# Attention and quantized linear layer: score banks in PSUM split two and three instead of three and two

## The chip, the cores and the metric

One core of one Trainium2 chip. The time is device microseconds of one execution, median of three runs.

## What is computed

The input is `x` of shape (8, 512, 128), float32. One layer: attention with 16 heads of width 8, rotary embedding on queries and keys, causal softmax, output projection, residual and layer norm; then a linear layer whose input and weights are rounded to an FP6 grid in blocks of 32, residual and layer norm again. Cut to what matters here:

```python
q, k, v = proj(x, wq, bq), proj(x, wk, bk), proj(x, wv, bv)   # (8, 16, 512, 8)
q, k = rope(q), rope(k)
att = softmax(where(causal, q @ k.T / sqrt(8), -1e10))
x = layernorm(x + (att @ v) @ wp.T + bp)
x = layernorm(x + fp6_blocks(x) @ fp6_blocks(w).T + b)
```

## The kernel before, in words

A batch has 16 heads in four groups of four. For each group the scores are made twice on TensorE, in bfloat16 with queries and keys split into three parts. The first time (`score_unit`, L507) queries stand on the partitions; a unit of scores fills one PSUM bank of 512 columns, a matmul of a mask is added (L536), and VectorE takes row maxima from it (`row_maxima`, L836, reductions at L842). A group has ten units: units 0 to 3 are one reduction of 512, units 4 to 7 are a row block of 384 and one of 128 columns (two matmuls, two reductions), units 8 and 9 are two row blocks of 256 (two matmuls, one reduction). `split_maxima` (L855) splits the maxima, `turn_max` (L580) turns them on TensorE, ScalarE copies them (`max_rows`) and SyncE sends them into the stacked queries, so that the second time the scores come out of the matmul with the maximum subtracted. That second time (`softmax_bank`, L539) keys stand on the partitions, again ten banks a group; ScalarE takes the exponential of each (`exponentials`, L713, at L718) into `prob`. GpSimd clears the masked half (`mask`, L1064), and TensorE multiplies with the values (`value_part`, L559) into `val_ps`. ScalarE copies that to `y_raw` (`copy_y`, L721), TensorE turns it (`turn_y`, L588), VectorE divides by the sums (`norm_y`, L869).

PSUM has eight banks: three for maxima (`max_ps`), two for exponentials (`exp_ps`), one for values, two for everything else (`misc_ps`). Each set is used as a ring. A unit of scores waits until the reduction of the unit that had its bank is done (semaphore `max_done`): `max_bank` (L306) goes round three banks over the 20 units of two groups and starts again at the first, so that this unit is mostly three back, two back for the first two units of an even group and five back for the third. A bank of exponentials waits for the one two back (`exp_done`, L546).

The order of work on each engine is written out by hand. After a prelude (projections of batches 0 and 1, the scores of groups 0 and 1 of batch 0 for the maxima, L622 to L626) the loop `body(b, par)` goes over four groups `g` and ten slots `k`. In each slot TensorE issues a score unit `k` of the group two ahead (for g = 2 and 3 that is group 0 and 1 of the next batch), then bank `k` of the exponentials of group `g`, then at k = 0, 2, 6 a part of the value product of the group before, and then what the table `MISC` has at this slot: at k = 3 (4 in group 2) turned maxima, at k = 9 (all groups) `turn_y`, in groups 0 and 1 the projections of the batch two ahead, the output projection and the linear layer, in group 3 at k = 8 `turn_xd`, which turns the dequantized rows. `ACT_AT`, `DVE_AT` and `POOL_AT` do the same for the other engines: in group 2 ScalarE has four parts of a layer norm at k = 0 to 3 (L735), the half ulp at k = 6 (`half_ulp`, L729, which waits for GpSimd's quotient at L461) and the y copy after the exponential of k = 7; VectorE has the block scales at k = 4 and, at k = 9, `binades` (L926 and L929, which wait for GpSimd's L473) ahead of group 3's maxima. In group 3 GpSimd has the mask of banks 2 and 3, a subtraction and `dequantize` (L467) one behind the other. Batches 6 and 7 have no batch two ahead and lack the projections; batch 7 has no scores for maxima in groups 2 and 3.

Of the kernel before, what the change touches and what calls it, by code (L numbers as in the profile page):

```python
# [31 lines left out]
ACT = mybir.ActivationFunctionType  # L32
X = mybir.AxisListType.X

P = 128
# [15 lines left out]
def build_layer(nc, x, xT_in, proj_wT, ffn_w, bias_cols, bias_rows, tables, out):  # L51
    B, T, C = x.shape
# [4 lines left out]
    SLOTS = 10  # L57
# [8 lines left out]
    with ExitStack() as ctx:  # L66
        def sb(name, shape, dt=F32):
            return ctx.enter_context(nc.sbuf_tensor(name, shape, dt))

        def ps(name, shape):  # L70
            return ctx.enter_context(nc.psum_tensor(name, shape, F32))

        def sem(name):
            return ctx.enter_context(nc.semaphore(name))
# [30 lines left out]
        prob = [sb(f"prob{i}", [P, SLOTS, T]) for i in range(2)]  # L105
# [21 lines left out]
        x2 = sb("x2", [P, NT, P])  # L127


        max_ps = [ps(f"max_ps{i}", [P, T]) for i in range(3)]  # L130
        exp_ps = [ps(f"exp_ps{i}", [P, T]) for i in range(2)]
        val_ps = ps("val_ps", [P, T])
        misc_ps = [ps(f"misc{i}", [P, T]) for i in range(2)]

# [37 lines left out]
        exp_done = sem("exp_done")  # L172
# [70 lines left out]
        def is_at(b, *ns):  # L243
            return b in ns
# [61 lines left out]
        def max_bank(g, u):  # L306


            m = SLOTS * (g % 2) + u
            before = [j for j in range(m - 2 * SLOTS, m) if (j % (2 * SLOTS)) % 3 == m % 3][-1]  # L310
            return max_ps[m % 3], m - before

        def head(g, c):

            return 2 * g + c // 2, c % 2
# [169 lines left out]
        def _(pe):  # L485
# [21 lines left out]
            def score_unit(b, g, u, par):  # L507

                n = SLOTS * NG * b + SLOTS * g + u
                bank, ago = max_bank(g, u)  # L510
                if u == 0 and g == 0 and is_at(b, 1):
                    pe.wait_ge(ones_in[1], 16 * 2)
# [26 lines left out]
            def softmax_bank(b, g, k, par):  # L539

                n = NG * SLOTS * b + SLOTS * g + k
                if k == 0:
                    pe.wait_ge(maxrow_in, 32 * (NG * b + g + 1))
                if not (is_at(b, 0) and g == 0 and k < 2):
                    pe.wait_ge(exp_done, n - 1)
                if k < 4:  # L546
                    parts = [(k, 0, 0)]
                elif k < 8:
                    parts = [(k - 4, 3, 0), (k - 4, 1, P)]
                else:  # L550
                    parts = [(2 * (k - 8), 2, 0), (2 * (k - 8) + 1, 2, 2 * P)]
                for c, j, at in parts:
                    p, s = head(g, c)
                    last = nc.tensor.matmul(exp_ps[k % 2][:, at:at + T - j * P],  # L554
                                            ks[par][:, s, p, j * P:(j + 1) * P],
                                            qs[par][:, p, j * P:T], start=True, stop=True)
                last.then_inc(exp_full, 1)
# [70 lines left out]
            def body(b, par):  # L628
# [3 lines left out]
                for g in range(NG):  # L632
                    for k in range(SLOTS):
                        if g < 2:
                            score_unit(b, g + 2, k, par)
                        elif not is_at(b, B - 1):
                            score_unit(b + 1, g - 2, k, 1 - par)
                        softmax_bank(b, g, k, par)
                        if k in VALUES_AT and not (first and g == 0):
                            for j in VALUES_AT[k]:  # L640
# [38 lines left out]
        def _(act):  # L679
# [33 lines left out]
            def exponentials(b, g, k):  # L713
                n = NG * SLOTS * b + SLOTS * g + k
                act.wait_ge(exp_full, n + 1)
                if k == 0 and not (is_at(b, 0) and g < 2):
                    act.wait_ge(val_full, NG * b + g - 1)
                nc.scalar.activation(prob[g % 2][:, k, :], exp_ps[k % 2][:, :], ACT.Exp,  # L718
                                     scale=EXP_SCALE).then_inc(exp_done, 1)

            def copy_y(b, g):  # L721
# [38 lines left out]
            def body(b, par):  # L760
                order = dict(misc_order(b))
                for g in range(NG):
                    for k in range(SLOTS):
                        exponentials(b, g, k)
                        if order.get((g, k)) == "max":
                            if g < NG - 1:
# [49 lines left out]
        def _(dve):  # L816
# [19 lines left out]
            def row_maxima(b, g, u):  # L836
                dve.wait_ge(max_full, SLOTS * NG * b + SLOTS * g + u + 1)
                bank, _ = max_bank(g, u)
                nm = rowmax[:, g % 2, 0, :, 0, :, 0].rearrange("p s (q i) -> p s q i", q=2)

                def reduce(to, scores):
                    return V.tensor_reduce(to, scores, X, ALU.max)  # L842

                if u < 4:
                    p, h = u // 2, u % 2
                    reduce(nm[:, h, p, 3:4], bank[:, :]).then_inc(max_done, 1)
                elif u < 8:
                    p, h = (u - 4) // 2, u % 2
                    reduce(nm[:, h, p, 2:3], bank[:, 0:3 * P])
                    reduce(nm[:, h, p, 0:1], bank[:, 3 * P:T]).then_inc(max_done, 1)  # L850
                else:
                    reduce(nm[:, :, u - 8, 1], bank[:, :].rearrange("p (h w) -> p h w", h=2))\
                        .then_inc(max_done, 1)
# [368 lines left out]
```

## Time and profile before

| | |
|---|---|
| median of 3 runs | 405.53 us |
| lowest, highest | 405.22, 406.51 us |
| the profiled execution's own time | 406.07 us |
| its span, first to last instruction | 404.3 us |
| busy in the span: TensorE, VectorE, ScalarE, GpSimd | 343.8, 320.6, 274.5, 241.1 us |
| mean granted clock of TensorE | 0.950 |

The profile is of one execution. In its rows PE is TensorE's matmuls, PEld its weight loads (which run beside matmuls), DVE VectorE, ACT ScalarE, POOL GpSimd. L with a number is a line of the kernel. A wait_ge on TensorE stands ahead of the weight load, so the start of a weight load is the place to see when a wait ended. The end of a matmul is modelled and includes its way through the array, so that consecutive matmuls overlap in the rows.

### The profile page before, as it was taken

To read this page: it belongs to the slowest core of one execution; us is meant where nothing else is said; L and a number is where in the kernel's file an instruction comes from. 1 tells how busy PE (TensorE), PEld (TensorE's weight loads), DVE (VectorE), ACT (ScalarE), POOL (GpSimd) and SP (SyncE) were. 2 spreads that over 40 slices of the span, in tenths; PEclk is the share of its full clock that TensorE was granted. 3 is DMA by queue.
4 is the path that set the end of the run, shared out by engine and by line. 5 is a ranking of instruction groups with operands and counts; after the bars stand their busy time and mean duration, and the time that the engine had idled before them with its cause. 6 is when DMAs were issued, how large, how long until landed. Compare 5 with 4: busy or idle time off the path is not lost.

```text
span 404.3 us, 8050 instructions
## 1 busy us (share of the span) xinstructions
PE 343.8 (85%) x2785; PEld 183.6 (45%) x2817; DVE 320.6 (79%) x833; ACT 274.5 (68%) x534; POOL 241.1 (60%) x314
## 2 busy tenths in 40 slices
PE   3506899999999999999999999999999999987512
PEld 1103555455345644555455644554456445532301
DVE  2949988878988899889889898889988998852472
ACT  3240588777876887688867887688767776778131
POOL 7057167436784768665884788477854374548421
PEclk9658999999999999999999999999999999999955
DMA  4296522281208420750357031833065000100000
GB/s 172 90 224 181 119 44 81 83 193 19 80 26 190 79 97 11 185 106 2 106 146 148 2 105 63 182 50 106 3 159 106 29 1 2 30 28 27 1 26 28
DMA packets 27109, 33.69 MB, mean 83 GB/s; under 512 B 3136, under 2 KB 24032, under 8 KB 25696
## 3 DMA queue, kind: packets, MB, share of 16 engines
q1 hardware_dynamic: 25420, 31.20, 30.7%
q10 hardware_dynamic: 1648, 1.97, 2.0%
q8 instruction: 23, 0.38, 0.4%
q14 instruction: 18, 0.15, 0.1%
HBM read 17.96 MB, written 14.68 MB: 81 GB/s over the span
## 4 chain that ended last, share of the span: by engine, by line
PE 55%; DVE 14%; POOL 11%; ACT 9%; issue 5%; DMA 3%; POOLq 0%; SPq 0%; ACTq 0%; DVEq 0%
PE val_ps L574 13%; PE max_ps L533 11%; PE exp_ps L554 10%; DVE rowmax L842 7%; PE misc L503 5%; PE misc L489 5%; PE max_ps L536 5%; ACT prob L718 4%; PE misc L496 3%; POOL prob L1077 2%; POOL xq L461 2%; ACT x L735 2%; DMA ks<-k_parts 2%; POOL rot_a L444 2%; POOL rot_b L439 2%
## 5 line engine op out<-in xcount | busy, mean ns | idle before, releaser
L842 DVE TENSOR_REDUCE rowmax<-max_ps 128x1 f32<-128x384 f32 (+2 forms) x448 | 213.5, 528 | 29.8 <-PE max_ps L536 27.4
L718 ACT ACTIVATE prob<-exp_ps 128x512 f32<-128x512 f32 x320 | 185.6, 595 | 66.2 <-PE exp_ps L554 63.6
L1077 POOL TENSOR_SCALAR_AFFINE_SELECT prob<-prob 128x512 f32<-128x512 f32 (+1 forms) x160 | 87.2, 547 | 118.4 <-ACT prob L718 118.0
L554 PE MATMUL exp_ps<-qs,ks 128*128 128x512 bf16 (+2 forms) x510 | 120.8, 300 | 8.1 <-ACT prob L718 6.2
L533 PE MATMUL max_ps<-ks,qs 128*128 128x384 bf16 (+3 forms) x482 | 112.5, 300 | 11.7 <-DMA ks<-k_parts 9.6
L574 PE MATMUL val_ps<-prob,val 128*32 128x512 f32 (+3 forms) x1024 | 88.4, 441 | 0.5 <-issue 0.5
L533 PEld LDWEIGHTS max_ps<-ks,qs 128*128 128x128 bf16 x512 | 44.1, 98 | 87.5 <-issue 51.4
L536 PE MATMUL max_ps<-causal_bf,ident_bf 128*128 128x256 bf16 (+1 forms) x320 | 80.9, 253 | 2.2 <-DVE rowmax L842 0.5
L554 PEld LDWEIGHTS exp_ps<-qs,ks 128*128 128x128 bf16 x512 | 46.0, 98 | 38.8 <-ACT prob L718 21.8
L735 ACT ACTIVATE x<-x,nmr,rstd 128x128 f32<-128x128 f32 x60 | 28.7, 487 | 19.8 <-DVE nmr L903 19.8
L536 PEld LDWEIGHTS max_ps<-causal_bf,ident_bf 128*128 128x128 bf16 x320 | 31.6, 99 | 11.6 <-issue 0.3
L574 PEld LDWEIGHTS val_ps<-prob,val 128*32 128x32 f32 x1024 | 22.3, 108 | 24.1 <-issue 20.6
L692 ACT ACTIVATE rot_b<-misc,bcol 64x512 f32<-64x512 f32 x32 | 21.9, 683 | 10.6 <-PE misc L496 5.0
L444 POOL TENSOR_TENSOR rot_a<-rot_a,rot_b 128x512 f32<-128x512 f32 x14 | 17.8, 1270 | 17.9 <-DVE rot_b L439 17.1
L496 PE MATMUL misc<-xT,wT 128*128 128x512 f32 x32 | 20.1, 722 | 8.7 <-DMA wT<-proj_wT 5.0
L489 PE MATMUL misc<-tab,y_raw 128*128 128x128 f32 x128 | 20.0, 279 | 1.3
L724 ACT ACTIVATE y_raw<-val_ps 128x512 f32<-128x512 f32 x32 | 18.9, 592 | 2.1 <-PE val_ps L574 2.1
L822 DVE SCALAR_TENSOR_TENSOR rot_a<-misc,bcol,tab 128x512 f32<-128x512 f32 x16 | 12.0, 747 | 9.2 <-ACT rot_b L692 9.0
L489 PE MATMUL misc<-tab,rnd 128*128 128x128 f32 x32 | 5.6, 303 | 15.1 <-DVE rnd L467 12.4
L873 DVE RECIPROCAL rden<-misc 128x16 f32<-128x16 f32 x32 | 8.0, 249 | 12.1 <-PE misc L489 12.1
L1091 POOL TENSOR_TENSOR rstd<-vpe,half 128x4 f32<-128x4 f32 x16 | 16.4, 1022 | 1.3
L489 PEld LDWEIGHTS misc<-tab,y_raw 128*128 128x128 f32 x128 | 14.3, 141 | 5.4 <-ACT y_raw L724 5.2
(84 smaller groups left out, 355.1 us busy)
## 6 DMA issues: line engine op xcount, KB each, us to landing
qs<-q_parts SPq DMA_DIRECT2D x14, 384.0 KB
ks<-k_parts SPq DMA_DIRECT2D x14, 384.0 KB, 6.2
q_parts<-part SPq DMA_DIRECT2D x8, 384.0 KB, 2.6
k_parts<-part SPq DMA_DIRECT2D x7, 384.0 KB, 2.6
xT<-xT SPq DMA_DIRECT2D x8, 256.0 KB, 3.2
q_parts<-part SPq DMA_DIRECT2D x8, 256.0 KB, 2.9
x_res<-x SPq DMA_DIRECT2D x8, 256.0 KB, 3.0
y<-x SPq DMA_DIRECT2D x8, 256.0 KB, 2.7
```

Of the source, the lines that this page charges most:

```text
L444: eng.tensor_tensor(rot_a[:, which, :], rot_a[:, which, :], rot_b[:, which, :], ALU.add)\
L489: last = nc.tensor.transpose(use.ps[:, i * P:(i + 1) * P], src(i), ident)
L496: nc.tensor.matmul(use.ps[:, :], wT[:, w, :], xT[par][:, :], start=True, stop=True)\
L533: nc.tensor.matmul(bank[:, at:at + width], qs[par][:, p, i * P:width], ks[par][:, s, p, 0:width], start=at == 0, stop=False, skip_group_ch ...
L536: nc.tensor.matmul(diagonal, ident_bf[:, :], mask, start=False, stop=True, skip_group_check=True).then_inc(max_full, 1)
L554: last = nc.tensor.matmul(exp_ps[k % 2][:, at:at + T - j * P], ks[par][:, s, p, j * P:(j + 1) * P], qs[par][:, p, j * P:T], start=True, st ...
L574: last = nc.tensor.matmul(val_ps[32 * c:32 * c + VW, j * P:T], val[par][:, j, 4 * g + c, :], pr, start=j == 0, stop=j == 2, skip_group_che ...
L692: last = nc.scalar.activation(rot_b[to:to + 64, which, :], use.ps[at:at + 64, :], ACT.Identity, bias=bcol[at:at + 64, which:which + 1])
L718: nc.scalar.activation(prob[g % 2][:, k, :], exp_ps[k % 2][:, :], ACT.Exp, scale=EXP_SCALE).then_inc(exp_done, 1)
L735: one = nc.scalar.activation(h[:, i, :], h[:, i, :], ACT.Identity, bias=nmr[:, which, i:i + 1], scale=rstd[:, which, i:i + 1])
L842: return V.tensor_reduce(to, scores, X, ALU.max)
L1077: G.affine_select(out=at, in_=at, compare_op=ALU.is_ge, fill=0.0, base=0, pattern=pattern, channel_multiplier=-1).then_inc(masked, 1)
```

## The change

`max_ps` has two banks and is gone round by the unit's number in its group, so each unit waits for the reduction of the one two back. `exp_ps` has three banks, gone round by the running number over all batches, and bank n waits for the exponential three back. Nothing else is touched: the same instructions in the same order on each engine.

```diff
--- before.py
+++ after.py
@@ -127,8 +127,8 @@
         x2 = sb("x2", [P, NT, P])
 
 
-        max_ps = [ps(f"max_ps{i}", [P, T]) for i in range(3)]
-        exp_ps = [ps(f"exp_ps{i}", [P, T]) for i in range(2)]
+        max_ps = [ps(f"max_ps{i}", [P, T]) for i in range(2)]
+        exp_ps = [ps(f"exp_ps{i}", [P, T]) for i in range(3)]
         val_ps = ps("val_ps", [P, T])
         misc_ps = [ps(f"misc{i}", [P, T]) for i in range(2)]
 
@@ -306,9 +306,11 @@
         def max_bank(g, u):
 
 
-            m = SLOTS * (g % 2) + u
-            before = [j for j in range(m - 2 * SLOTS, m) if (j % (2 * SLOTS)) % 3 == m % 3][-1]
-            return max_ps[m % 3], m - before
+            return max_ps[u % 2], 2
+
+        def exp_bank(n):
+
+            return exp_ps[n % 3]
 
         def head(g, c):
 
@@ -541,8 +543,8 @@
                 n = NG * SLOTS * b + SLOTS * g + k
                 if k == 0:
                     pe.wait_ge(maxrow_in, 32 * (NG * b + g + 1))
-                if not (is_at(b, 0) and g == 0 and k < 2):
-                    pe.wait_ge(exp_done, n - 1)
+                if not (is_at(b, 0) and g == 0 and k < 3):
+                    pe.wait_ge(exp_done, n - 2)
                 if k < 4:
                     parts = [(k, 0, 0)]
                 elif k < 8:
@@ -551,7 +553,7 @@
                     parts = [(2 * (k - 8), 2, 0), (2 * (k - 8) + 1, 2, 2 * P)]
                 for c, j, at in parts:
                     p, s = head(g, c)
-                    last = nc.tensor.matmul(exp_ps[k % 2][:, at:at + T - j * P],
+                    last = nc.tensor.matmul(exp_bank(n)[:, at:at + T - j * P],
                                             ks[par][:, s, p, j * P:(j + 1) * P],
                                             qs[par][:, p, j * P:T], start=True, stop=True)
                 last.then_inc(exp_full, 1)
@@ -715,7 +717,7 @@
                 act.wait_ge(exp_full, n + 1)
                 if k == 0 and not (is_at(b, 0) and g < 2):
                     act.wait_ge(val_full, NG * b + g - 1)
-                nc.scalar.activation(prob[g % 2][:, k, :], exp_ps[k % 2][:, :], ACT.Exp,
+                nc.scalar.activation(prob[g % 2][:, k, :], exp_bank(n)[:, :], ACT.Exp,
                                      scale=EXP_SCALE).then_inc(exp_done, 1)
 
             def copy_y(b, g):
```

## Rows read from the trace of the kernel before

**Rows 1.** The page: engine slices in tenths (40 over the span) and the largest group.
```profile
PE   3506899999999999999999999999999999987512
...
DVE  2949988878988899889889898889988998852472
...
L842 DVE TENSOR_REDUCE rowmax<-max_ps 128x1 f32<-128x384 f32 (+2 forms) x448 | 213.5, 528 | 29.8 <-PE max_ps L536 27.4
```

**Rows 2.** Waits of TensorE's matmuls, whole span: us in total, times, longest.
```profile
PE exp_ps L554 <- ACT prob L718: 6.2, 12, 1.3
...
PE max_ps L533 <- DVE rowmax L842: 2.0, 8, 0.9
```

**Rows 3.** Windows: length, busy PE, PEld, DVE, ACT, POOL (instructions), clock, DMA share, GB/s.
```profile
144.51:187.98 43.47, 41.77 (x351) 22.72 (x354) 37.96 (x101) 34.18 (x68) 30.70 (x40) 1.00 0.38 93
...
360.00:380.00 20.00, 15.41 (x140) 7.33 (x142) 4.71 (x12) 13.30 (x27) 13.08 (x16) 1.00 0.05 15
```

**Rows 4.** Waits of TensorE's weight loads in 189.9 to 198.9, group 2 of batch 3.
```profile
PEld exp_ps L554 <- ACT prob L718: 2.2, 5, 0.8
```

**Rows 5.** Timeline of the weight loads at the end of that group: start, length, [idle before].
```profile
196.99 0.13 PEld L533 LDWEIGHTS max_ps<-ks,qs 128*128 128x128 bf16 x2
...
198.49 0.42 PEld L489 LDWEIGHTS misc<-tab,y_raw 128*128 128x128 f32 x4 [0.37 <-ACT y_raw L724]
```

**Rows 6.** ScalarE's timeline and the chain that ended last, same place.
```profile
196.84 0.63 ACT L729 ACTIVATE mag<-xq 128x512 f32<-128x512 f32 x1 [0.34 <-POOL xq L461]
...
197.95 0.50 ACT y_raw L724
```

**Rows 7.** Timeline of the first scores (prelude), weight loads and reductions.
```profile
29.66 0.11 PEld L533 LDWEIGHTS max_ps<-ks,qs 128*128 128x128 bf16 x1 [11.11 <-issue]
...
30.42 0.69 DVE L842 TENSOR_REDUCE rowmax<-max_ps 128x1 f32<-128x512 f32 x1 [4.03 <-PE max_ps L536]
...
31.16 0.12 PEld L533 LDWEIGHTS max_ps<-ks,qs 128*128 128x128 bf16 x1 [0.30 <-DVE rowmax L842]
...
31.62 0.68 DVE L842 TENSOR_REDUCE rowmax<-max_ps 128x1 f32<-128x512 f32 x1
```

**Rows 8.** Timeline, group 3 of batch 3: unit 2's weight load, unit 0's reduction.
```profile
200.85 0.10 PEld L533 LDWEIGHTS max_ps<-ks,qs 128*128 128x128 bf16 x1
...
201.59 0.68 DVE L842 TENSOR_REDUCE rowmax<-max_ps 128x1 f32<-128x512 f32 x1
```

**Rows 9.** Timeline, same group: ScalarE, GpSimd, and TensorE's matmuls around slot 8.
```profile
203.12 0.60 ACT L718 ACTIVATE prob<-exp_ps 128x512 f32<-128x512 f32 x1 [0.78 <-PE exp_ps L554]
...
204.94 0.40 POOL L1077 TENSOR_SCALAR_AFFINE_SELECT prob<-prob 128x256 f32<-128x256 f32 x1
...
206.61 0.38 PE L554 MATMUL exp_ps<-qs,ks 128*128 128x256 bf16 x2
207.53 0.66 PE L489 MATMUL misc<-tab,rnd 128*128 128x128 f32 x4 [0.54 <-POOL rnd L467]
```

**Rows 10.** Timeline, group 3 of batch 0: unit 6's load, unit 4's two reductions.
```profile
75.19 0.76 DVE L842 TENSOR_REDUCE rowmax<-max_ps 128x1 f32<-128x384 f32 x2
...
75.60 0.26 PEld L533 LDWEIGHTS max_ps<-ks,qs 128*128 128x128 bf16 x2
```

**Rows 11.** Timeline, batch 4, groups 0 and 1: two loads, two reductions.
```profile
214.16 0.67 DVE L842 TENSOR_REDUCE rowmax<-max_ps 128x1 f32<-128x512 f32 x1
...
214.50 0.26 PEld L533 LDWEIGHTS max_ps<-ks,qs 128*128 128x128 bf16 x2
...
219.97 0.68 DVE L842 TENSOR_REDUCE rowmax<-max_ps 128x2 f32<-128x512 f32 x1
...
220.37 0.10 PEld L533 LDWEIGHTS max_ps<-ks,qs 128*128 128x128 bf16 x1
```

**Rows 12.** Timeline, batch 0, group 1's first unit, and the reduction two units back.
```profile
51.14 0.10 PEld L533 LDWEIGHTS max_ps<-ks,qs 128*128 128x128 bf16 x1
...
51.64 0.68 DVE L842 TENSOR_REDUCE rowmax<-max_ps 128x2 f32<-128x512 f32 x1
```

## The prediction

> **What bounds the kernel now.** I read the page first, for shares and slices [rows 1]. TensorE stands at nine tenths or more in each slice from the sixth on until the tail, VectorE is close behind at eight or nine (its largest group is the row maxima, 448 reductions), so a lead that one has on the other is short. Second, who waits for whom on TensorE [rows 2]: exponentials 6.2 us over the whole run, row maxima 2.0 us. By this view the exponentials' ring is the tight one. Third, the length of one batch as a window [rows 3]: 43.47 us with 37.96 us of VectorE in it. The batches repeat: from batch 2 on, until the projections run out in batch 6, each event stands as long after its like as this window is wide. Below, "group g of batch b" is the stretch of the loop where unit k of the scores two groups ahead is issued and then bank k of the exponentials; all times are of batch 3 and of batch 4's first half unless I say otherwise, and each batch is said to have what these have.
>
> **The bank given to the exponentials.** In group 2 TensorE's weight loads wait five times for ScalarE, 2.2 us together, the longest 0.8 us ahead of bank 9 [rows 4]. A third bank removes these. But right behind bank 9 TensorE turns y, and this has to wait for the copy of y on ScalarE: the turn starts at 198.49 [rows 5]. That copy ends a chain that no exponential bank feeds [rows 6]: ScalarE's half ulp waits for GpSimd's quotient and starts at 196.84, the exponential of bank 7 stands behind it in order, and y is copied from 197.95 on, for 0.50. ScalarE is the late one here, its exponentials were ready. So in group 2 TensorE would get to the turn earlier and stand there: gain 0, as long as that chain is the cover. In the other groups of these batches I find only one more such wait, at bank 6 of group 3; I take 0.1 us for it, below. In the last two groups of batch 7, where no scores are left, some of [rows 2]'s 6.2 us can come back; the turns of y cover group 2 of it again, so I take 0.4 us, between 0 and 3. Bounds for this part: 0 to what a rival below takes.
>
> **The bank taken from the maxima.** Before, unit n waits for the reduction three units back (two for the first two units of every second group, five for the third). After, always for the one two units back. The price at a place is: end of reduction n-2, plus the wake-up, minus the time at which the scores' weights are loaded now. The wake-up is seen in the prelude [rows 7]: the first reduction ends at 30.42 + 0.69 = 31.11, the fourth unit's load is at 31.16, so 0.05. I went through all units like that. Many fall short, but most of these follow one that has already pushed them later, or lie under a cover. Place by place:
>
> (a) *Prelude.* Twenty units are issued without exponentials, VectorE back to back. From load to reduction the first unit needs 29.66 to 30.42 = 0.76 [rows 7]. Third unit after: 31.16 + 0.76 = 31.92; now its reduction starts at 31.62 [rows 7]. That is 0.3 for each two units, for the six or so before TensorE's clock is up: +0.9. After that a unit is quicker and fits into the 0.6 of the reduction between, nearly: 0 for the rest, at most 0.1 a unit.
>
> (b) *Group 3, unit 2.* VectorE is held by its two passes over the binades (they wait for GpSimd) and only then reduces unit 0: 201.59 + 0.68 = 202.27 [rows 8]. TensorE loads unit 2 at 200.85 now, on the third bank [rows 8]. After: 202.32, +1.48. Behind it on TensorE's queue stand exponential bank 2, four value products and everything to the end of the group; ScalarE has slack there and follows. Six places (batches 1 to 6, the last 1.1).
>
> (c) *Given back.* At slot 8 of group 3 TensorE stands until 207.53 for the dequantized rows of GpSimd. The last two matmuls ahead start at 206.61; two take 0.38 as the profile draws them, of which the second's own share is 0.11, so TensorE is through at about 206.83: 0.7 lost [rows 9]. Arriving 1.4 later it doesn't stand. GpSimd comes later too: its mask at 204.94 needs bank 3 of the exponentials, at 203.12 + 0.60 now [rows 9], 1.48 later at 205.2, so 0.3 later than now, and so with the dequantized rows, at 207.8, still ahead of TensorE at 208.2. So -0.7, in batches 1 to 5. Bounds: 0 to 0.7.
>
> (d) *Units 5/6 and 8/9, back to back.* Here TensorE issues a slot faster than VectorE reduces a unit (in two reductions for units 4 to 7), even where VectorE has no lag. Group 3 of batch 0 shows it: unit 6 is loaded at 75.60 while the reductions of unit 4 end at 75.19 + 0.76 = 75.95 [rows 10]. Price 0.40; units 8 and 9 are alike. Where a projection lies between units there is no price. For group 3 this adds 0.40, less the 0.1 of the exponential's wait there, after (b) has taken VectorE's lag away.
>
> So a group 3 costs 1.48 - 0.7 + 0.3 = 1.1: five times 1.1, and 1.4 in batch 6, +6.9.
>
> (e) *Groups 0 and 1.* Nothing absorbs here: I find no wait of TensorE between 209 and 230. Unit 5: loaded 214.50, reduction 214.16 + 0.67 = 214.83, +0.38; first unit of the next group: 220.37, reduction 219.97 + 0.68 = 220.65, +0.33 [rows 11]. Unit 2 behind it falls short too, by less than it has been pushed. With 0.06 of small change 0.77 a batch, four batches: 3.1. Batch 1 has 0.4; batches 6 and 7, which lack the projections, have five pairs like (d): 2.0. Together +5.5.
>
> (f) *Batch 0.* First unit of the scores in group 1: loaded 51.14, reduction 51.64 + 0.68 = 52.32, +1.2 [rows 12]. Five places like (d) at 0.4: +2.0. Together +3.2.
>
> (g) *Group 2.* The waits for maxima add up to 0.65 (unit 9: 196.99 to 197.64) [rows 5], but TensorE no longer stands for exponentials, so scores and bank 9 are out by 198.2, ahead of 198.49. Cover: the chain of [rows 6]. Gone, it would be up to 0.65 in each of five batches.
>
> Sum: 0.9 + 6.9 + 5.5 + 3.2 - 0.4 = +16.1 us. The profiled execution itself took 406.07 us (span 404.3, and 1.8 around it), so 422.2; the median of the runs is 0.54 lower: 421.6 us.
>
> **Rivals.** *The bubble goes (faster).* The regular stand ahead of the exponentials, 2.2 us in group 2 of each of batches 1 to 5, is real lost time and the waits for maxima fall into what it leaves: 405.5 - 5 x 2.2 = 394.5. It decides at the turn of y: it must move ahead of 198.49. For it: [rows 2, 4]. Against: the chain of [rows 6], and TensorE having no slack where (b) and (e) lie. Chance 0.03; that gains and losses meet within 0.3%: 0.02. (The Trainium skill, page Perfetto Trace Analysis, Optimization Strategy, reads a gap that repeats on the engine that should be saturated as a sign that too few PSUM or SBUF buffers are there; by that rule the third exponential bank takes the bubble out and this rival is right. The trace has the bubble, and under it a second releaser.)
>
> *Only the long waits count.* The pairs of (d) are taken up by slack that I don't see: 5 x 0.8 + 1.1 + 1.2 + 0.9 + 5 x 0.33 - 0.4 = 8.5, 414.0. Chance 0.10.
>
> *Nothing is given back.* GpSimd is late by as much as TensorE, so (c) fails (3.5), and (g)'s cover falls short (3.2): 428.3. Chance 0.09.
>
> *The clock falls.* The waits of 1.5 us bring TensorE to its lower level of 1.2 GHz for the rest of group 3, 202.3 to 208.9: up to 6.6 more in six places, some 450 us at most. Against it: at 360 to 380 TensorE is busy 15.41 of 20 and granted 1.00 [rows 3]. Chance 0.02. (The Trainium skill, page TensorE: Matmul & The Clock Gate, section on psum-queue depth-cycling, tells of a kernel where short idling between matmul groups at the cycling of banks made the clock oscillate; here the row speaks against it.)
>
> **The numbers.** Forecast as summed: 0.74. The range 412 to 429 takes in both the neighbouring rivals and leaves out clock and faster ones. 0.3% is about what a measurement of this kernel can tell from no change. Faster 0.03, within 0.3% 0.03, slower 0.94.
>
> **What would show it.** After the change the waits of TensorE must name the row maxima where they named exponentials: in group 3 one of about 1.5 us at unit 2, six times; the wait for the dequantized rows gone; batches 45.3 us apart rather than 43.45; the turn of y in group 2 still right behind the y copy; the prelude some 1 us longer; the waits for exponentials near 0. The forecast is wrong if the batches' distance stays at 43.5 or falls, if exponential waits stay, or if the granted clock leaves 1.00 in the middle.

## The result

The changed kernel takes 419.37 us, median of 4 runs (418.74 to 419.81), against 405.78 us for the kernel before, median of 4 in the same comparison (405.22 to 406.51): a ratio of 1.0333, 95% interval 1.0309 to 1.0356. The profiled execution took 419.81 us, span 418.1.

From the page of the kernel after, TensorE's clock and the two groups that use the traded banks (L844 and L556 are L842 and L554 of before):

```profile
PEclk9656999999999999999999999999999999998955
...
L844 DVE TENSOR_REDUCE rowmax<-max_ps 128x1 f32<-128x384 f32 (+2 forms) x448 | 217.4, 530 | 39.1 <-PE max_ps L538 35.6
...
L556 PE MATMUL exp_ps<-qs,ks 128*128 128x512 bf16 (+2 forms) x510 | 120.0, 299 | 0.8 <-ACT prob L720 0.7
```

A reduction takes as long as before, but VectorE now stands 39.1 us ahead of them instead of 29.8 [rows 1]: it is fed later, not slower. In the waits of TensorE's matmuls maxima and exponentials have traded places against [rows 2]:

```profile
PE max_ps L535 <- DVE rowmax L844: 16.0, 28, 1.1
...
PE exp_ps L556 <- ACT prob L720: 0.7, 2, 0.5
```

The length of a batch, as a window from the first score unit of a group 2 to that of the next batch (columns as in [rows 3]):

```profile
195.18:239.94 44.76, 41.61 (x351) 22.92 (x354) 38.43 (x101) 34.18 (x68) 30.82 (x40) 1.00 0.37 91
```

44.76 us where [rows 3] has 43.47, with the same instructions and the full clock: +1.3 a batch, where the forecast had batches 45.3 us apart. I took the start of the weight load of each score unit in both traces; the difference, after minus before, says where the time went:

| stretch | forecast, us | measured, us |
|---|---|---|
| prelude, up to the last unit of batch 0's group 0 (50.56 to 53.37) | +0.9 | +2.8 |
| rest of batch 0 (79.47 to 83.77 at batch 1) | +3.2 | +1.5 |
| groups 0 and 1, batches 1 to 7 | +5.5 | +3.1 |
| group 2, batches 1 to 6 | 0 | under 0.1 |
| group 3, batches 1 to 6 | +6.9 | +5.1 |
| last two groups of batch 7, and the tail | -0.4 | +1.2 |
| together | +16.1 | +13.7 |

Group 3 of batch 3, the place of [rows 8], in the timeline after:

```profile
209.55 0.10 PEld L535 LDWEIGHTS max_ps<-ks,qs 128*128 128x128 bf16 x1 [1.44 <-DVE rowmax L844]
...
209.78 0.10 PEld L556 LDWEIGHTS exp_ps<-qs,ks 128*128 128x128 bf16 x1
...
208.47 0.43 DVE L931 TENSOR_SCALAR mag<-mag 128x512 f32<-128x512 f32 x1
208.82 0.68 DVE L844 TENSOR_REDUCE rowmax<-max_ps 128x1 f32<-128x512 f32 x1
```

The reduction behind the binades ends at 208.82 + 0.68 = 209.50; unit 2 is loaded 0.05 later, a wait of 1.44 in the weight loads. Slot 8 of that group, the place of [rows 9], TensorE's matmuls:

```profile
215.38 0.38 PE L556 MATMUL exp_ps<-qs,ks 128*128 128x256 bf16 x2
215.60 0.60 PE L491 MATMUL misc<-tab,rnd 128*128 128x128 f32 x4
```

No wait any more. TensorE's stand for the dequantized rows (0.54 in [rows 9], where the end of the matmul ahead is modelled) is gone, and at the weight loads 0.76 of what unit 2 had cost comes back there. Group 2 of batch 3, the place of [rows 5, 6], weight loads and ScalarE:

```profile
204.89 0.11 PEld L535 LDWEIGHTS max_ps<-ks,qs 128*128 128x128 bf16 x2 [0.25 <-DVE rowmax L844]
...
205.71 0.42 PEld L491 LDWEIGHTS misc<-tab,y_raw 128*128 128x128 f32 x4 [0.37 <-ACT y_raw L726]
...
205.07 0.59 ACT L726 ACTIVATE y_raw<-val_ps 128x512 f32<-128x512 f32 x1
```

Unit 9 of the scores waits for a reduction now and bank 9 of the exponentials for nothing, and the turn of y starts where it did: right behind the y copy, 10.53 us from the group's first unit, 10.51 before.

### The profile page after: what moved, and what is told of

Its sections match the earlier page's. It is cut to its first block, busy times and chain, and to the rows that moved or that the text cites. A ratio compares the mean times of both kernels' runs of the same rounds, so it can differ in the third digit from the quotient of the medians.

```text
span 418.1 us, 8050 instructions
## 1 busy us (share of the span) xinstructions
PE 347.6 (83%) x2785; PEld 185.1 (44%) x2817; DVE 324.1 (78%) x833; ACT 275.0 (66%) x534; POOL 241.7 (58%) x314
## 4 chain that ended last, share of the span: by engine, by line
PE 46%; DVE 19%; POOL 10%; DMA 10%; ACT 6%; issue 5%; SPq 3%; POOLq 0%; ACTq 0%; DVEq 0%
PE val_ps L576 12%; PE max_ps L535 11%; DVE rowmax L844 9%; DMA ks<-k_parts 8%; PE exp_ps L556 8%; PE max_ps L538 4%; PE misc L505 4%; PE misc L491 3%; POOL prob L1079 3%; PE misc L498 2%; ACT prob L720 2%; SPq L329 2%; POOL xq L475 2%; POOL xq L463 2%; POOL rot_a L446 2%
## 5 line engine op out<-in xcount | busy, mean ns | idle before, releaser
L844 DVE TENSOR_REDUCE rowmax<-max_ps 128x1 f32<-128x384 f32 (+2 forms) x448 | 217.4, 530 | 39.1 <-PE max_ps L538 35.6
L535 PE MATMUL max_ps<-ks,qs 128*128 128x384 bf16 (+3 forms) x482 | 114.9, 305 | 27.2 <-DVE rowmax L844 16.0
L556 PE MATMUL exp_ps<-qs,ks 128*128 128x512 bf16 (+2 forms) x510 | 120.0, 299 | 0.8 <-ACT prob L720 0.7
L535 PEld LDWEIGHTS max_ps<-ks,qs 128*128 128x128 bf16 x512 | 40.7, 98 | 118.0 <-DVE rowmax L844 63.8
L576 PE MATMUL val_ps<-prob,val 128*32 128x512 f32 (+3 forms) x1024 | 89.5, 445 | 0.5 <-issue 0.4
L538 PE MATMUL max_ps<-causal_bf,ident_bf 128*128 128x256 bf16 (+1 forms) x320 | 82.0, 256 | 4.8 <-DMA ks<-k_parts 3.2
L556 PEld LDWEIGHTS exp_ps<-qs,ks 128*128 128x128 bf16 x512 | 49.2, 98 | 23.9 <-ACT prob L720 4.8
L451 POOL TENSOR_TENSOR rot_b<-rot_a,part 128x512 f32<-128x512 f32 x14 | 16.2, 1158 | 0.0
```

The lines of the kernel that those rows point to most:

```text
L535: nc.tensor.matmul(bank[:, at:at + width], qs[par][:, p, i * P:width], ks[par][:, s, p, 0:width], start=at == 0, stop=False, skip_group_ch ...
L538: nc.tensor.matmul(diagonal, ident_bf[:, :], mask, start=False, stop=True, skip_group_check=True).then_inc(max_full, 1)
L556: last = nc.tensor.matmul(exp_bank(n)[:, at:at + T - j * P], ks[par][:, s, p, j * P:(j + 1) * P], qs[par][:, p, j * P:T], start=True, stop ...
L576: last = nc.tensor.matmul(val_ps[32 * c:32 * c + VW, j * P:T], val[par][:, j, 4 * g + c, :], pr, start=j == 0, stop=j == 2, skip_group_che ...
```

## The experiments

The kernel before has 405.4 to 405.7 us as its median in all these comparisons. My theory, with the result known: the two banks for maxima cost at named places, the third bank for exponentials gives nothing before the last two groups of batch 7, and the prelude with the ten units behind it, which I had at 0.9 us, lost 2.8 for a reason of its own. The rivals: the exponential bank pays, and the maxima cost all the more; the prelude's loss comes from a transfer.

### Both rings on two banks

```diff
-        exp_ps = [ps(f"exp_ps{i}", [P, T]) for i in range(3)]
+        exp_ps = [ps(f"exp_ps{i}", [P, T]) for i in range(2)]
```

with the places and waits of before for the exponentials.

> The changed kernel with its third exponential bank left unused: maxima on two banks, exponentials on two. My theory (the y copy covers group 2, the exponential bank gives next to nothing): about 0.1 us a batch at bank 6 of group 3 and up to 1 us in the last two groups, so 419.4 + 1 to 2 = 420.4 to 421.4 us, with TensorE's turn of y in group 2 still right behind ScalarE's y copy. Rival (the waits ahead of the exponentials were lost time that the third bank gave back): 2.2 us more in each of five batches, about 430 us.

417.96 us, ratio 1.0306 (1.0274 to 1.0339). Not 430, so the rival is out; but below the 420 I expected too. Its weight loads of the first score unit in group 2 of batches 3 and 4:

```profile
194.77 0.10 PEld L535 LDWEIGHTS max_ps<-ks,qs 128*128 128x128 bf16 x1
...
239.50 0.10 PEld L535 LDWEIGHTS max_ps<-ks,qs 128*128 128x128 bf16 x1
```

44.73 us, against 44.76 with the third bank. I ran the pair again, side by side on one chip.

> The changed kernel once more, in five rounds beside the next one, to give the third exponential bank its sign: the run with two and two came out lower (418.0) than the change (419.4) in runs taken apart from each other. Expected 417.5 to 419.5 us.

> Maxima on two banks, exponentials on two, beside the changed kernel on the same chip. Theory: the third exponential bank changes no unit of batches 1 to 6, so the two are within 1 us of each other, either way. Rival: it pays at least 2.2 us a batch, so this one is over 5 us slower.

418.99 us, 1.0332 (1.0306 to 1.0359), for the change; 417.81 us, 1.0311 (1.0285 to 1.0337), for two and two. From unit 40 to unit 300 (from the first unit of group 2 of batch 0 to the first of batch 7) the first takes 283.07 us and the second 283.17 (65.47 to 348.54, 64.32 to 347.49). So in six and a half batches of the loop the third exponential bank is worth 0.1 us. From the first bank of exponentials of group 2 of batch 7 to the last instruction the first takes 47.20 us, the second 47.55, the kernel before 47.61: worth 0.35 to 0.4 there.

Two and two comes out lower both times, by 1.4 and 1.2 us, which is inside the intervals, and the traces do not put it down to the banks. In the second pair its first score unit begins 1.25 us sooner (28.22, 29.47), at a place that no bank of exponentials feeds. In the first pair 1.24 lie in that last stretch, which takes 48.76 us in the profiled execution of the change and 47.52 with two and two: there the clock fell in the one and not in the other (see the tail, below). What moves the start of the prelude stays open.

### The prelude

Three banks in the prelude, the third being the idle exponential one:

```diff
+            if b == 0 and g < 2:
+                return (max_ps + exp_ps[2:])[(SLOTS * g + u) % 3], 3
```

> The changed kernel, but the 20 score units of the prelude also use the third exponential bank, which is idle there: three banks in the prelude, two and three after it. If the prelude's loss (unit 24 stands 2.8 us later than in the kernel before) comes from the two banks there, it is gone: 419.4 - 2.8 = 416.6 us, and the granted clock from 33 us on is 1.00 as in the kernel before. If the loss has another source (a transfer, the start), the time stays at 419.4.

416.13 us, 1.0271 (1.0246 to 1.0297). First unit of the prelude, first unit behind it, and a window of 2 us in between:

```profile
29.24 0.10 PEld L536 LDWEIGHTS max_ps<-ks,qs 128*128 128x128 bf16 x1 [11.01 <-issue]
...
43.38 0.10 PEld L536 LDWEIGHTS max_ps<-ks,qs 128*128 128x128 bf16 x1 [1.10 <-issue]
...
40.00:42.00 2.00, 1.50 (x9) 0.63 (x9) 2.00 (x8) 0.00 (x0) 0.00 (x0) 1.00 0.48 119
```

14.14 us for the prelude; the kernel before takes 14.13 (29.66 to 43.79), the changed one 16.44 (29.50 to 45.94). It is the banks, no transfer. But by the forecast's sum two banks, at 0.76 us from load to reduction, should cost 0.9, not 2.3. The changed kernel's reductions there, and its clock:

```profile
30.26 1.29 DVE L844 TENSOR_REDUCE rowmax<-max_ps 128x1 f32<-128x512 f32 x2 [3.90 <-PE max_ps L538]
31.76 1.29 DVE L844 TENSOR_REDUCE rowmax<-max_ps 128x1 f32<-128x512 f32 x2 [0.21 <-PE max_ps L538]
33.37 1.42 DVE L844 TENSOR_REDUCE rowmax<-max_ps 128x1 f32<-128x384 f32 x4 [0.32 <-PE max_ps L538]
35.04 1.42 DVE L844 TENSOR_REDUCE rowmax<-max_ps 128x1 f32<-128x384 f32 x4 [0.26 <-PE max_ps L538]
```

```profile
32.00:34.00 2.00, 1.78 (x8) 0.60 (x6) 1.68 (x4) 0.00 (x0) 2.00 (x3) 0.50 0.93 293
36.00:38.00 2.00, 1.04 (x6) 0.38 (x4) 1.74 (x4) 0.00 (x0) 1.45 (x1) 0.85 0.46 157
40.00:42.00 2.00, 1.53 (x6) 0.47 (x7) 1.82 (x3) 0.00 (x0) 0.00 (x0) 0.51 0.06 12
```

The reductions come in pairs with a hole of 0.2 to 0.3 us behind each, and the holes don't stop after six units as I had it: the clock is still at 1.2 GHz (0.50) at 34 us, and falls again at 40, where the kernel before has 0.81 and 1.00 in the same two windows. Is it the clock that makes the holes last, or the ring? One extra matmul behind each unit:

```diff
+                nc.tensor.matmul(exp_ps[2][:, 0:2 * P], ident_bf[:, :],
+                                 causal_bf[:, :, :].rearrange("p w c -> p (w c)"), start=True, stop=True)
```

> The changed kernel with one extra matmul of 256 columns behind each of the 20 score units of the prelude, into the idle exponential bank; nobody reads it. Theory 1: two banks leave TensorE so idle in the prelude that its clock stays at the lower level, and that is most of the 2.8 us: with the extra matmuls the clock rises and stays, some 1.5 to 2 us come back, 417.4 to 417.9 us. Theory 2: the loss is the wait itself (load, matmuls and reduction one behind the other), whatever the clock: nothing comes back or the extra matmuls cost, 419.4 to 420.4 us.

416.83 us, 1.0291 (1.0255 to 1.0328), with runs from 415.8 to 418.9: the time alone says little. Its windows:

```profile
32.00:34.00 2.00, 2.00 (x11) 1.00 (x11) 1.78 (x3) 0.00 (x0) 2.00 (x2) 0.50 1.02 325
...
40.00:42.00 2.00, 1.88 (x12) 0.79 (x13) 2.00 (x4) 0.00 (x0) 0.00 (x0) 1.00 0.06 12
```

The clock doesn't fall the second time, but still rises late. The prelude takes 15.51 us (29.71 to 45.22), 0.9 less. (The same prelude differs between traces: on two banks it takes 16.09 to 16.81 us in six traces, on three 14.13 to 14.46 in six.) So I kept TensorE at work ahead of the prelude as well, in the time in which it waits for the first keys: 70 such matmuls there, and one behind each unit.

> The changed kernel with 70 extra matmuls of 256 columns in TensorE's idle time ahead of the prelude's first score unit and one behind each of the 20 units, all into the idle exponential bank. TensorE's clock should then be 1.00 from the first unit on. If the prelude's loss is all clock, units 0 to 20 take the 14.1 us of the kernel before (or less) instead of 16.4. If the two banks alone cost 0.1 us a unit and less, 14.1 to 15.1 us. If the clock has no part, 16 us and more. Time: 416.8 to 418 us.

415.26 us, 1.0244 (1.0207 to 1.0281), 1.5 less than the least that I had expected. The prelude does not account for that alone: in this trace its first unit also begins 1.44 us sooner than in the changed kernel's.

```profile
28.06 0.10 PEld L535 LDWEIGHTS max_ps<-ks,qs 128*128 128x128 bf16 x1 [0.78 <-DMA ks<-k_parts]
...
42.35 0.10 PEld L535 LDWEIGHTS max_ps<-ks,qs 128*128 128x128 bf16 x1 [0.36 <-DMA qs<-q_parts]
...
32.00:34.00 2.00, 1.82 (x13) 0.84 (x12) 2.00 (x7) 0.00 (x0) 2.00 (x2) 1.00 0.74 245
```

At 2.4 GHz from the first unit on, on two banks, the prelude takes 14.29 us. So with the clock up 2.15 of the 2.31 us are gone, and the 0.16 that are left are less than preludes on the same number of banks differ by.

Nor is it the clock alone. On three banks it falls as well in some traces, and costs next to nothing. The kernel before with the binades later (below), first unit of the prelude, first unit behind it, and the same window of 2 us:

```profile
28.80 0.10 PEld L533 LDWEIGHTS max_ps<-ks,qs 128*128 128x128 bf16 x1 [10.99 <-issue]
...
42.94 0.10 PEld L533 LDWEIGHTS max_ps<-ks,qs 128*128 128x128 bf16 x1 [0.98 <-DMA qs<-q_parts]
...
40.00:42.00 2.00, 2.00 (x12) 1.07 (x10) 2.00 (x8) 0.00 (x0) 0.00 (x0) 0.53 0.74 184
```

14.14 us at a granted 0.53 there, and VectorE is busy all 2.00 us, where the changed kernel has 1.82. So it takes both: at the lower level a unit takes too long to hide in the one reduction between on two banks, and still hides on three; and on two banks the clock is at the lower level for longer, as it rises later (0.50 up to 36 us in the profile of the change, against 0.81 already at 32 to 34 us before). (The Trainium skill, page TensorE: Matmul & The Clock Gate, section A second HAM failure mode: psum-queue depth-cycling, says that cycling through PSUM banks can leave TensorE idle for short times often enough to make its clock oscillate. The trace of the change agrees as far as the clock goes, 0.50, 0.85, 1.00, 0.51; but the fall to 0.53 on three banks shows that the third bank does not prevent it.)

### Group 3: the binades

```diff
-                  "block_scales": (2, 4), "binades": (2, 9)}
+                  "block_scales": (2, 4), "binades": (3, 0)}
```

> The changed kernel with VectorE's two passes over the binades moved behind the first reduction of group 3 instead of ahead of it. If the wait of 1.5 us at unit 2 of group 3 comes from that reduction being late, the wait is gone; the wait for the dequantized rows (0.7 us) comes back in batches 1 to 5: 5 x 0.6 + 0.9 less, 415.5 us. If the binades feed the chain that sets the end of group 3, the time stays or grows: 419.4 to 422.8 us.

413.99 us, 1.0213 (1.0190 to 1.0236), 5.4 less than the change. Timeline of group 3 of batch 3, unit 2's weight load, then VectorE:

```profile
206.15 0.10 PEld L535 LDWEIGHTS max_ps<-ks,qs 128*128 128x128 bf16 x1
...
205.10 0.68 DVE L844 TENSOR_REDUCE rowmax<-max_ps 128x1 f32<-128x512 f32 x1
205.70 0.82 DVE L928 TENSOR_SCALAR mag<-xq 128x512 uint32<-128x512 uint32 x1
```

The first reduction is done in the time in which VectorE waited for GpSimd, and unit 2 waits no more. I had expected 415.5 us, since the wait for the dequantized rows would come back. It does, with 0.28 instead of 0.54, and what the pair of units 5 and 6 costs is taken up by it. So group 3 costs nothing in batches 1 to 5: at the first unit behind group 3 the trace stands 4.32, 4.81 and 5.30 us behind the kernel before in batches 1 to 3, the same as ahead of it. The same edit in the kernel before:

> The kernel before with the binades moved behind the first reduction of group 3, the edit that took the 1.5 us wait out of the changed kernel. With three banks TensorE does not wait at unit 2, so there is nothing to take out: 405.4 us, within 0.7. If the move shortens another chain by itself (the reduction in VectorE's idle time), it is faster here by the same 5 us as it was there: 400.4 us.

405.57 us, 0.9998 (0.9983 to 1.0014), 10 runs. The edit is worth nothing by itself: in the changed kernel it takes out the wait that two banks had made.

### Group 2: what covers it

The half ulp, ScalarE's part of the rounding, is moved behind the y copy, first in the kernel before, then in the changed one.

```diff
-                  "xd": (3, 8), "half_ulp": (2, 6), "norm1": [(2, 0), (2, 1), (2, 2), (2, 3)],
+                  "xd": (3, 8), "half_ulp": (2, 7), "norm1": [(2, 0), (2, 1), (2, 2), (2, 3)],
```

> The kernel before (three banks for maxima, two for exponentials) with ScalarE's half ulp of group 2 moved behind the y copy (slot 7 instead of 6). If the chain through GpSimd's quotient and the half ulp into the y copy is what ends group 2, TensorE's turn of y comes about 0.7 us earlier in batches 1 to 6, and with three banks for maxima this is kept: 405.4 - 6 x 0.65 = 401.5 us. If the exponentials' two banks are what ends group 2, nothing moves: 405.4 us.

403.18 us, 0.9934 (0.9909 to 0.9959): faster than both kernels, by less than expected. Batch 3, the turn of y, then TensorE around slot 8 of group 3:

```profile
196.74 0.42 PEld L489 LDWEIGHTS misc<-tab,y_raw 128*128 128x128 f32 x4 [0.36 <-ACT y_raw L724]
...
205.57 0.27 PE L554 MATMUL exp_ps<-qs,ks 128*128 128x256 bf16 x1
206.11 0.65 PE L489 MATMUL misc<-tab,rnd 128*128 128x128 f32 x4 [0.27 <-POOL rnd L467]
```

The group's scores start at 186.91 here (187.98 before), so the turn of y stands at 9.83 us instead of 10.51: 0.68 won, with two exponential banks. So the chain was the cover, not the banks. By the next batch 0.35 of it is left in each of batches 1 to 5, and 0.17 in batch 6: 1.9 us from unit 40 to unit 300.

> The same move in the changed kernel. Theory: the waits for maxima in group 2 let TensorE reach the turn of y only 0.3 us earlier, and in group 3 unit 2 still waits for the reduction behind the binades, whose start GpSimd sets, so nothing of it is kept: 419.4 us, at most 0.5 less. Rival: the third exponential bank, uncovered now, pays 0.65 us and more a batch: 415.5 us or less.

417.22 us, 1.0279 (1.0253 to 1.0305). In the loop nothing is kept: 283.21 us from unit 40 to unit 300 (64.71 to 347.92), the change 283.06. But in the last two groups of batch 7, which have no maxima, the exponentials end 2.8 us nearer to the kernel before (9.47 behind at the last bank, 12.24 at the first). Of this the move alone is 0.3, as the next experiment's trace, on two exponential banks, shows. There the rival was right: uncovered, the third bank works where nobody waits for maxima.

What took the other half of the gain in the kernel before? I thought the wait for the dequantized rows. GpSimd has a subtraction ahead of them in group 3; on top of the half ulp's move I put it behind them:

```diff
-                   "k_rest": (2, 6), "k_lo": (3, 3), "step_down": (2, 7),
+                   "k_rest": (2, 6), "k_lo": (3, 5), "step_down": (2, 7),
```

> The kernel before with the half ulp behind the y copy (403.2 us alone, half of its gain given up again at the wait for the dequantized rows) and GpSimd's subtraction for the keys' third part moved behind the dequantization in group 3 (slot 5 instead of 3), which brings the dequantized rows some 1.1 us forward. If that wait is what took the other half: 403.2 - 5 x 0.35 - 5 x 0.7 = 397.9 us. If another wait takes its place: 401 to 403 us.

403.73 us, 0.9957 (0.9939 to 0.9975): not faster than without, and above both of my forecasts. The wait is gone, group 3 is 0.5 us shorter (the first unit behind it at 20.09 us from the first of group 2, 20.57 without), and another has come. SyncE's queue in group 3 and beyond, batch 0; TensorE in batch 1; TensorE's waits from 60 to 360:

```profile
77.89 1.56 SPq L346 DMA_DIRECT2D k_parts<-part  x3
79.49 0.68 SPq L320 DMA_DIRECT2D xT<-xT  x1
```

```profile
84.66 1.12 PE L496 MATMUL misc<-xT,wT 128*128 128x512 f32 x2 [0.23 <-DMA xT<-xT]
```

```profile
PE misc L496 <- DMA xT<-xT: 1.8, 3, 1.0
```

The subtraction feeds a write on SyncE's queue; it starts at 77.89 instead of 76.56 without this move, the load of `x` behind it at 79.49 instead of 78.96, and in three batches the projection waits. So the wait for the rows did take the other half, and where it is gone a transfer takes its place.

### All together

> The changed kernel with three edits together: the idle exponential bank used in the prelude, the binades behind the first reduction of group 3, the half ulp behind the y copy. If the costs are separate places, the gains add: 3.2 (prelude) + 5.4 (group 3) + up to 0.35 a batch from the half ulp (with unit 2 no longer waiting it can be kept) + 2 in the tail = 406 to 410 us. If they share a place: 411 us and more.

408.49 us, 1.0068 (1.0046 to 1.0089), 10.9 us less than the change, of some 13.5 that the trade had cost. Alone the three edits gave 3.2, 5.4 and 2.2 us, so they add. What is left are the pairs and the single waits of batch 0 and of groups 0 and 1; no run takes these out one by one, and their prices are read from the two traces.

## Why the prediction was right, and where it was not

The direction, the range (412 to 429) and most of the places were right. The 421.6 us were 2.2 too many, and that they came so near is in part luck: in the profiled execution the prelude and the tail cost 3.5 us more than forecast, batch 0, groups 0 and 1 and group 3 together 5.9 less. Two slips in the recorded text change nothing in the sum: one slice of VectorE in [rows 1] stands at seven tenths, not eight or nine; and 6.6 us in six places are 39.6, so that the clock rival would end at 445 us on the kernel before and at 461 on the forecast, not at some 450.

*The given bank: right in the loop.* Group 2 is ended by the chain into the y copy. Shown by both kernels with the half ulp moved, and by the two with two exponential banks. For the last two groups and the tail -0.4 was forecast. In the profiled execution it is +1.2, in the second profile of the same kernel -0.4 (47.20 us against 47.61). TensorE ran ahead there as forecast and stood for 2.01 us at the turn of y in both; timeline and window of the first, then the timeline of the second:

```profile
378.04 1.12 PE L491 MATMUL misc<-tab,y_raw 128*128 128x128 f32 x4 [2.01 <-ACT y_raw L726]
```

```profile
378.00:380.00 2.00, 1.60 (x8) 1.06 (x13) 0.70 (x3) 1.34 (x3) 2.00 (x3) 0.50 0.29 81
```

```profile
378.31 0.66 PE L491 MATMUL misc<-tab,y_raw 128*128 128x128 f32 x4 [2.01 <-ACT y_raw L726]
```

In the first, what follows ran at half clock; in the second the clock stayed at 1.00. So the term holds where the clock stays up. What decides whether it falls there stays open.

*(a), the prelude: mis-sized.* 0.9 forecast, 2.3 over the 20 units and 2.8 with the ten behind them. I let the clock rise at the sixth unit because it did before, and took the price as nothing from there on; on two banks it rose later and fell again, and each unit at the lower level cost. The mechanism of the clock rival was real, in a place where I had not put it. In group 3, where I had, the clock is 1.00.

*(b) and (c), unit 2 of group 3 and what is given back: right.* Forecast +1.48 at the load and 1.1 in batch 6, measured +1.48 five times and 1.09 in batch 6. One slot on 1.29 of the 1.48 is left, see below. At slot 8 -0.76, forecast -0.7.

*(d) to (f), the pairs and the single waits: too large, and one of the two pairs costs nothing.* For batch 0 and groups 0 and 1 8.7 us were forecast, 4.6 measured. There are two reasons. The first is seen at unit 6 behind unit 5, in group 3 of batch 3, for which 0.40 was forecast. The load after:

```profile
213.05 0.11 PEld L535 LDWEIGHTS max_ps<-ks,qs 128*128 128x128 bf16 x2 [0.36 <-DVE rowmax L844]
...
212.24 0.76 DVE L844 TENSOR_REDUCE rowmax<-max_ps 128x1 f32<-128x384 f32 x2
```

It is moved by 0.06 + 0.34, as forecast, but two slots on only 0.20 of the 0.34 is left. In general 0.15 to 0.2 of each wait comes back at once. I put this down to the point at which I measured, the start of the weight load: the matmuls of the slot ahead are still running then, so the first part of a late load need not hold up the next one. In [rows 8]' place it can be read off: from unit 2's load to that of the exponentials it is 0.23 now (209.55 to 209.78); before it was 0.43, as the timeline had the latter at 201.28.

The second: (d) took units 8 and 9 to be like 5 and 6. The end of group 3 of batch 0, first the turn of y before, then unit 9 and the turn of y after:

```profile
79.08 0.42 PEld L489 LDWEIGHTS misc<-tab,y_raw 128*128 128x128 f32 x4 [0.36 <-ACT y_raw L724]
...
82.84 0.11 PEld L535 LDWEIGHTS max_ps<-ks,qs 128*128 128x128 bf16 x2 [0.36 <-DVE rowmax L844]
...
83.38 0.42 PEld L491 LDWEIGHTS misc<-tab,y_raw 128*128 128x128 f32 x4
```

Unit 9 is pushed by 0.36. But the turn of y, whose loads stood 0.36 us for the y copy before, now follows without a gap: it is 4.30 us behind the kernel before, no more than unit 8 is. The same in group 0 of batch 7: 12.54 behind at unit 8, 12.89 at unit 9, 12.54 at the next group's first unit. So (d) put a price on a wait that the next one, for the y copy, covers; for group 2 the prediction had looked for such a cover, here it had not. Group 3 costs 0.8, not 1.1; a batch's groups 0 and 1 cost 0.5, not 0.77; batch 0 1.5, not 3.2.

*(g), group 2's own waits: right*, under 0.1 in all.

The rival of the bubble fell with the kernels on two exponential banks; the one that nothing is given back fell with (c). The rival that only the long waits count was half right: pairs 8 and 9 are taken up by slack, pairs 5 and 6 are not.

## What to carry to other kernels

A ring of banks is worth what its last bank hides, and this is read at the places where the reader is late, not from the totals of waits. Of the 6.2 us of waits for exponentials 2.7 lie in the loop, where their removal was worth 0.1, since a later wait on the same engine ended them; the other 3.5, in the last two groups, were worth 0.4 at the end. And where only 2.0 us of waits for maxima stood, the bank hid over 13. For each wait that a change removes, look for the next releaser on that engine; for each that it adds, look for the wait behind it that may cover it, and measure at the matmul, not at the weight load. And where a ring is made shorter in a stretch in which TensorE has little else to do, work out the price at the lower clock too.

## What I had not expected of the hardware

The clock in the prelude: the same 20 units on two banks take 16.44 us at 0.50 for most of the time and 14.29 us at 1.00, with 90 matmuls added that nobody reads. On three banks they take 14.14 us although the clock is at 0.53 from 40 to 42 us.

One execution does not tell when the clock falls. TensorE stood for 2.01 us at the same turn of y in two executions of the changed kernel; in one the four matmuls behind it took 1.12 us at a granted 0.50, in the other 0.66 at 1.00. A wait of 1.44 us in group 3, in a loop that is otherwise full, left the clock at 1.00 each time.
